# A rounding pass moved to a DMA, a bias column moved from matmul to activation, and a GpSimd wait dropped, in a fused two-layer convolution block

### What does this kernel compute?

```python
def _L0_conv_ref(x, ...):                   # x is _gn(x)
    xh = _conv1x1(x, w_in, b_in)            # 128 -> 256 channels
    pooled = jnp.mean(xh, axis=(2, 3))
    hcx = jax.nn.relu(pooled @ kg_w1.T + kg_b1)
    kernels = (hcx @ kg_w2.T + kg_b2).reshape(b, c, K, K)    # a 3x3 kernel per image and channel
    y = depthwise_conv(xh, kernels, padding=1)
    y = y * jnp.tanh(jax.nn.softplus(y))    # Mish
    return _conv1x1(y, w_out, b_out)        # 256 -> 128 channels
...
x = x + _L0_conv_ref(_gn(x), ...)
x = x + _L1_conv_ref(_gn(x), ...)           # FFT over channels, two 128x128 maps, inverse FFT, ReLU
```

### What was edited?

Four things are changed together.

1. ScalarE no longer rounds x. GpSimd issues a DMA, `high(n)`, that reads strip n of x from device memory and writes it to `hi` as fp16, three strips ahead, as the last whole-strip step of its slot. GpSimd's `cast` waits for it and for the strip itself.
2. The matmul over the last column (L666) goes. A second bias column `beta_last`, the sum of the taps without the right column, is made once per image, and in all tiles but the first and last of an image `mish_conv` makes two passes: columns 0 to 70 with `beta`, column 71 with `beta_last`.
3. GpSimd's slot no longer waits for VectorE's first tap.
4. Small work is moved: on ScalarE `pooled_out`, `layer1_bias` and `kernels_out` go behind `squares_1` and one or two tap products; on GpSimd `pool_bias`, `kernel_bias` and `taps_halves` go behind the first tap sum, and `hidden_low` to the start of the next slot; the third `spread` goes from the first to the second half of strip 15, `tap_matrices` for it behind the fifth tap, and the last `taps_halves` to the start of the next image's strip 0, for which TensorE takes the last three taps of that image's first tile after the output products.

```diff
             def bias_out(i, ps):
...
-                act(spent[:, 0:TAPS], bk[:], ACT.Copy, accum_out=beta[:, i % 2:i % 2 + 1]).then_inc(s_beta, 1)
+                act(spent[:, 0:TAPS], bk[:], ACT.Copy, accum_out=beta[:, i % 2:i % 2 + 1])
+                act(spent[:, TAPS:TAPS + 6].rearrange("p (y x) -> p y x", x=2),
+                    bk[:].rearrange("p (y x) -> p y x", x=3)[:, :, 0:2], ACT.Copy,
+                    accum_out=beta_last[:, i % 2:i % 2 + 1]).then_inc(s_beta, 1)
...
-                act(hi[:, 8 * j:8 * j + 8, :], rows_of(strip(n)), ACT.Copy).then_inc(s_hi, 1)
...
             def mish_conv(n, t):
...
-                act(conv_mish(n, t), conv_out(t), ACT.Mish, bias=beta[:, par:par + 1]).then_inc(s_wa, 1)
+                if edge_tile(n, t):
+                    act(dst, src, ACT.Mish, bias=b0).then_inc(s_wa, 1)
+                else:
+                    act(dst[:, :, 0:CW - 1], src[:, :, 0:CW - 1], ACT.Mish, bias=b0)
+                    act(dst[:, :, CW - 1:CW], src[:, :, CW - 1:CW], ACT.Mish, bias=b1).then_inc(s_wa, 1)
...
-                        else:
-                            mm(o[:, :, CW - 1:CW], vb[:, i % 2, :], valid[:, 1:5, CW - 1:CW], start=False, stop=False)
...
                 conv(n, 0, slice(0, 5))
                 small_0(n)
-                conv(n, 0, slice(5, TAPS))
+                first = n % STRIPS == 0
+                conv(n, 0, slice(5, 6 if first else TAPS))
                 if m >= 0:
                     layer1(m, 0)
                 if n >= 1:
                     product_out(n - 1, 0)
+                if first:
+                    conv(n, 0, slice(6, TAPS))
...
+            def high(n):
+                b, s, j = n // STRIPS, n % STRIPS, n % 4
+                if n >= 3:
+                    eng.wait_ge(s_cv, 2 * (n - 3) + 1)
+                if n >= 4:
+                    eng.wait_ge(s_xm, 3 * (n - 4) + 3)
+                    eng.wait_ge(s_lo, n - 3)
+                eng.dma_start(hi[:, 8 * j:8 * j + 8, :].rearrange("p r c -> p (r c)"),
+                              x[b, :, s * SP:(s + 1) * SP]).then_inc(s_hi[j], 16)
...
+            for n in range(3):
+                high(n)
             cast(0)
             cast(1)
...
             def slot(n):                    # GpSimd
-                eng.wait_ge(s_tap, NB * n + 1)
+                if s == 13 and b < B - 1:
+                    hidden_low(b + 1)
+                if s == 0 and b >= 1:
+                    taps_halves(b, 2)
                 if m >= 1:
                     add(m - 1, 1)
                 if n + 2 < N:
                     cast(n + 2)
+                if n + 1 < N:
+                    tap_add(n + 1, 1)
                 if s == 12 and build:
                     pool_bias(b + 1)
                 if s == 13 and build:
                     kernel_bias(b + 1)
                 if s in (14, 15) and build:
-                    taps_halves(b + 1, 0 if s == 14 else 2)
-                if n + 1 < N:
-                    tap_add(n + 1, 1)
+                    taps_halves(b + 1, s - 14)
                 if m >= 0:
                     add(m, 0)
                 if n + 1 < N:
                     for k in range(2, EXTRA + 1):
                         tap_add(n + 1, k)
+                if n + 3 < N:
+                    high(n + 3)
```

More of the change, by code:

```diff
@@ L58, in sem @@
             return ctx.enter_context(nc.semaphore(name))
-        vectors = sb("vectors", [C, 304])
+        vectors = sb("vectors", [C, 306])
         taken = [0]
@@ L103, in conv_preact_kernel @@
         lb = few(2)
-        beta = few(2)
+        beta, beta_last = few(2), few(2)
         bp = [few(2), few(2)]
@@ L141, in conv_preact_kernel @@
         s_valid = sem("s_valid")
-        s_hi = sem("s_hi")
+        s_hi = [sem(f"s_hi{j}") for j in range(4)]
         s_lo = sem("s_lo")
@@ L223, in conv_out, with edge_tile @@
             return psA[:, t, 0:4 * CW].rearrange("p (r c) -> p r c", c=CW)
+        def edge_tile(n, t):
+            return (n % STRIPS, t) in ((0, 0), (STRIPS - 1, 1))
         def conv_mish(n, t):
@@ L484, in _ @@
             eng.wait_ge(s_zero, 5)
-            cast(0)
-            cast(1)
             stats_group("x", 0, small_bank(0))
@@ L512, in slot @@
                     mish_conv(n - 1, 1)
[L513 to L520, removed]
                 if n >= 2:
@@ L526, in slot @@
                     tap_product(n + 1, 0)
+                if s == 12 and build:
+                    pooled_out(b + 1, small_bank(1))
+                if s == 3 and b >= 1:
+                    layer1_bias(b - 1, small_bank(1))
+                if n + 1 < N:
                     tap_product(n + 1, 1)
+                if s == 13 and build:
+                    kernels_out(b + 1, small_bank(1))
                 mish_conv(n, 0)
@@ L658, in conv @@
                                       start=(tap == ORDER[0] and w is wh and src is hi), stop=(tap == ORDER[-1] and w is wl and r == todo[-1][0]))
[L660 to L665, removed]
-                            mm(o[:, :, CW - 1:CW], vb[:, i % 2, :], valid[:, 1:5, CW - 1:CW], start=False, stop=False)
+                    if tap == ORDER[0] and edge_tile(n, t):
+                        v0 = 0 if s == 0 else 2
+                        mm(o, vb[:, i % 2, :], valid[:, v0:v0 + 4, :], start=False, stop=False)
                     if tap == ORDER[-1]:
@@ L744, in small_0 @@
                 b, s = n // STRIPS, n % STRIPS
-                if 12 <= s and b < B - 1:
+                if 12 <= s < 15 and b < B - 1:
                     eng.wait_ge(s_wa, 2 * n)
@@ L752, in small_0 @@
                         spread(b + 1, 0, small_bank(1))
-                    if s == 15:
-                        spread(b + 1, 2, small_bank(1))
                 if s == 3 and b >= 1:
@@ L778, in small_1 @@
                 b, s = n // STRIPS, n % STRIPS
-                if b < B - 1 and s in (10, 12, 13, 14):
+                if b < B - 1 and s in (10, 12, 13, 14, 15):
                     eng.wait_ge(s_wa, 2 * n + 1)
@@ L786, in small_1 @@
                         bias_rows(b + 1, small_bank(0))
-                    if s == 14:
-                        spread(b + 1, 1, small_bank(0))
+                    if s >= 14:
+                        spread(b + 1, s - 13, small_bank(0))
                 if b >= 1 and s == 1:
@@ L798, in bank_0_free @@
                 eng.wait_ge(s_wa, 2 * n - 1)
+                if s == 0:
+                    eng.wait_ge(s_wt, 3 * b + 3)
                 if b < B - 1:
@@ L977, in slot @@
                     tap_matrices(b + 1, 0, small_bank(1))
-                if s == 15 and build:
-                    tap_matrices(b + 1, 2, small_bank(1))
                 tap(n, 3)
@@ L985, in slot @@
                 side_tap(n, 5)
-                if s == 14 and build:
-                    tap_matrices(b + 1, 1, small_bank(0))
+                if s >= 14 and build:
+                    tap_matrices(b + 1, s - 13, small_bank(0))
                 tap(n, 6)
@@ L1096, in fold_1 @@
                 P.tensor_scalar(lpt[:, i % 2, :], lt[:], st["1"]["r"][:, 0:1], None, ALU.mult).then_inc(s_lpt, 1)
+            def high(n):
[7 more added lines that the diff above has]
+                              x[b, :, s * SP:(s + 1) * SP]).then_inc(s_hi[j], 16)
             def cast(n):
                 j = n % 4
-                eng.wait_ge(s_hi, n + 1)
+                eng.wait_ge(s_hi[j], 16 * (n // 4 + 1))
+                if n < STRIPS:
+                    eng.wait_ge(s_first[n], 16)
+                else:
+                    eng.wait_ge(s_xin[n % 4], 16 * (n // 4 - 3))
                 P.tensor_tensor(lo[:, 8 * j:8 * j + 8, :], rows_of(strip(n)), hi[:, 8 * j:8 * j + 8, :],
```

16 lines of the change are left out of this document (2 added, 14 removed).

### What did one profiled run look like?

One profiled execution on the slowest core, in us unless ns is written; L12 is line 12 of the kernel. 1 busy time (PEld: TensorE's weight loads), 2 busy tenths in 40 slices (PEclk: granted clock), 3 DMA queues, 4 the chain that ended last, 5 costly groups with the idle time before them and its releaser, 6 DMA issues.

```text
span 3895.3 us, 65845 instructions
## 1 busy us (share of the span) xinstructions
PE 3759.3 (97%) x22348; PEld 2259.9 (58%) x22348; DVE 3525.0 (90%) x4778; ACT 3448.4 (89%) x5604; POOL 2632.5 (68%) x2132
## 2 busy tenths in 40 slices
PE   4899999999999999999999999999999999999998
PEld 2555655656555555555556555565655556556554
DVE  5899989899998989989899898998989899899996
ACT  4988999898998989989899998999989999898875
POOL 3456676776767767677777767767677776777763
PEclk8999999999999999999999999999999999999999
DMA  3112333333233333333333332333333233231223
GB/s 139 64 46 85 109 108 110 103 109 114 98 114 103 109 109 105 113 104 109 103 112 111 104 110 102 112 111 103 109 104 113 105 109 111 103 113 71 74 73 124
DMA packets 111292, 401.86 MB, mean 103 GB/s; under 512 B 13232, under 2 KB 14320, under 8 KB 110704
## 3 DMA queue, kind: packets, MB, share of 16 engines
q1 hardware_dynamic: 110960, 397.66, 29.5%
HBM read 263.39 MB, written 134.22 MB: 102 GB/s over the span
## 4 chain that ended last, share of the span: by engine, by line
PE 77%; ACT 7%; POOL 4%; issue 3%; DVE 2%; ACTq 0%; POOLq 0%
PE psA L657 35%; PE psBO L703 19%; PE psL L712 9%; PE psBO L681 2%; PE psBO L683 2%; PE psBO L682 2%; ACT tprod L413 2%; POOL tsum L1110 2%; PE psBO L692 1%; ACT XS L454 1%; PE psBO L694 1%; PE psBO L693 1%; ACT xh L386 1%; PE psA L666 1%; DVE accS L924 1%
## 5 line engine op out<-in xcount | busy, mean ns | idle before, releaser
L657 PE MATMUL psA<-hi,wa 128*128 128x288 f16 (+4 forms) x9792 | 1938.6, 280 | 0.8 <-DVE wtmp L881 0.8
L912 DVE SCALAR_TENSOR_TENSOR accB<-xh,vectors,accB 128x1024 f32<-128x1024 f32 x1280 | 1640.1, 1281 | 0.0
L1110 POOL TENSOR_TENSOR tsum<-tsum,tprod 128x1024 f32<-128x1024 f32 x512 | 1210.6, 2364 | 315.9 <-ACT tprod L413 315.9
L924 DVE SCALAR_TENSOR_TENSOR accS<-side,vectors,accS 128x448 f32<-128x448 f32 x2048 | 1398.6, 683 | 24.1 <-ACT accS L422 14.9
L657 PE MATMUL psA<-lo,wa 128*128 128x288 f16 (+5 forms) x4896 | 1322.0, 280 | 0.0
L657 PEld LDWEIGHTS psA<-hi,wa 128*128 128x128 f16 x9792 | 926.8, 98 | 328.7 <-issue 63.0
L703 PE MATMUL psBO<-wm,woutt 128*128 128x512 f32 x2048 | 963.2, 593 | 3.6 <-DVE X L934 2.1
L1114 POOL TENSOR_TENSOR X<-X,zt 128x512 f32<-128x512 f32 x480 | 612.4, 1276 | 464.3 <-DVE accB L912 394.7
L1102 POOL TENSOR_TENSOR lo<-X,hi 128x1024 f16<-128x1024 f32 x256 | 547.6, 2139 | 359.2 <-ACT hi L371 356.9
L703 PEld LDWEIGHTS psBO<-wm,woutt 128*128 128x128 f32 x2048 | 386.5, 190 | 482.4 <-issue 481.0
L413 ACT ACTIVATE tprod<-xh,vectors 128x1024 f32<-128x1024 f32 x512 | 583.6, 1140 | 31.4 <-POOL tsum L1110 29.4
(11 more groups left out here) (166 smaller groups left out, 3434.6 us busy)
## 6 DMA issues: line engine op xcount, KB each, us to landing
X<-in_x_dram SPq DMA_DIRECT2D x256, 512.0 KB, 3.3
out_dram<-X SPq DMA_DIRECT2D x256, 512.0 KB, 2.6
XS<-in_x_dram SPq DMA_DIRECT2D x240, 512.0 KB, 3.3
X<-in_w_t_dram SPq DMA_DIRECT2D x2, 1152.0 KB, 17.6
w1t<-in_w_t_dram SPq DMA_DIRECT2D x1, 256.0 KB, 2.8
wint<-in_w_in_t_dram SPq DMA_DIRECT2D x1, 128.0 KB, 2.3
woutt<-in_w_out_t_dram SPq DMA_DIRECT2D x1, 128.0 KB, 2.8
wm<-in_cos_m_dram SPq DMA_DIRECT2D x1, 64.0 KB, 4.1
```

The lines of the kernel that those rows point to most:

```text
L657: last = mm(o[:, r:r + q, 0:cols], w, src[:, at:at + q, SIDE + dx - 1:SIDE + dx - 1 + cols], start=(tap == ORDER[0] and w is wh and src is ...
L912: V.scalar_tensor_tensor(out=rows_of(accB[:]), in0=xh[:, 8 * j + dy:8 * j + dy + 8, dx:dx + W], scalar=kk[i % 2][:, TAPS + k:TAPS + k + 1] ...
L924: V.scalar_tensor_tensor(out=side_out(), in0=side[:, 8 * j + dy:8 * j + dy + 8, dx:dx + SIDE], scalar=kk[i % 2][:, k:k + 1], in1=side_out( ...
L1110: P.tensor_tensor(tsum[:], tsum[:], tprod[:], ALU.add).then_inc(s_ta, 1)
```

### How fast was the old version?

| | us |
|---|---|
| median of three runs | 3897.74 |
| lowest and highest | 3896.47, 3899.86 |
| the profiled execution, its own time | 3897.35 |
| its span, first to last instruction | 3895.3 |
| TensorE busy | 3759.3 (97%) |
| VectorE busy | 3525.0 (90%) |
| ScalarE busy | 3448.4 (89%) |
| GpSimd busy | 2632.5 (68%) |

### Did it help?

Run time went down by 2.4%.

The changed kernel takes 3804.19 us (median of four runs, 3803.16 to 3805.73), beside 3898.8 us of the kernel before (median of four runs too): ratio 0.9758, 95% interval 0.9741 to 0.9775. It is 95 us faster. The forecast was 3811 us, and the measured time lies inside its range. The profiled execution took 3804.32 us.

What follows compares the result with a forecast made beforehand. TensorE was taken to bound ordinary slots (14.17 us), VectorE and ScalarE 0.75 us behind. Terms -98 - 42 + 52 + 2 + 3.8 - 4 = -86 us, from 3897.35 to 3811 us; range 3757 to 3870.

Steps and rivals of the forecast that it cites:

- The matmul's price: TensorE, last-column matmul (L666): 0.22 us a tile by its neighbours' starts, 447 tiles, 98 us gained.
- Old waits: TensorE's waits at strips 3, 12 and 13, 2.9 us an image, counted as gone: -42 us.
- new waits: TensorE at strips 12 (1.25 us) and 3 (1.05), plus 1.3 for VectorE meeting GpSimd's add: +52 us.
- c: How long GpSimd is held by issuing the rounding DMA; taken as 1.0 us, between 0.33 and 2.14.
- port meetings: VectorE, late after strips 14 and 15, meets GpSimd's add once per image: 1.3 us, between 0 and two meetings.
- signs of being wrong: Ordinary slots: TensorE's products wait for GpSimd's difference, first taps follow idle time or take up to 2.5 us; or c far from 1.
- the +2 us of the sum: TensorE, split of an image's first tile: a cost of +2 us in the sum.
- The small Mish: ScalarE's second Mish of 4 columns per tile: 0.26 us each, 0.5 a slot, counted at nothing.
- The start: Three early rounding DMAs join the first loads, on the path to the statistics: +3.8 us.
- The ring: GpSimd's 8.14 us of passes, 0.3 of handovers and L: hidden until L = 5.3; slower rival (4030 us), chance 0.13.
- L: Time from the rounding DMA's start to its landing: 3.6 to 5.4 us, taken as 4.3.
- The blocked port: Rival: GpSimd's add blocks VectorE's first tap, slots some 14.0 us, 0.26 of 0.43 lost, 3873 us; chance 0.13.

### Why was the prediction right?

The sum was -86 us, the profiled executions differ by 3897.35 - 3804.32 = 93. The mechanism was right: TensorE sets the ordinary slot, its slot shrinks by the matmul's price, and the DMA stays hidden. How the 93 us divide was partly wrong, and the errors offset each other.

- The matmul's price was read from its neighbours' starts and not from its own 0.18 us, and the slot came out as forecast (13.73 for 13.74). TensorE's busy time in an image fell by 6.23 us; 30 tiles at 0.22 would be 6.6. As time of the kernel it is less than the 98 us of the sum: 74 with the rest of the change in place, 62 alone, because shorter work of TensorE turns into waits at strips that other chains set. The rest of the change stood in the sum with +12 and was worth -18. So one term was 24 us too large and the others together 30 us too small; that the total came this close is luck in this respect.
- Old waits -42, new waits +52. Measured over an image, 2.87 us became 2.60, so the pair is -4 and not +10. Single terms were off: at strip 12 0.73 us for 1.25, because c is 0.59 and not 1.0 (with 0.59 the same sum gives 0.59 + 0.43 - 0.18 = 0.84); at strip 3 1.05, as forecast; at strip 0 0.7 us behind evacuations in place of the 1.3 for port meetings. Taking out the meeting left these 0.7 us where they were, so that step had the wrong cause: by the traces it is the first tile split around the output products. A c far from 1 us was one of the signs of being wrong; 0.59 takes 0.41 x 2 x 14.5 = 12 us from the sum. Counting the old waits as gone also hid how much the orders do: with the old orders (and the rounding on ScalarE) the waits grew to 5.6 us.
- No run shows the +2 us of the sum, for the split of an image's first tile, as a cost on TensorE itself. In the kernel before, a matmul of one kind follows one of another at the usual distance (the four output products at 1492.47 and the next kind at 1494.19: 4 x 0.43 us). What the split costs by the traces is the 0.7 us of waits at strip 0, 0.7 x 14.5 = 10 us.
- The small Mish cost nothing in the ordinary slots of the changed kernel, where ScalarE has 12.75 of 13.73 us, and 0.15 us apiece in ScalarE's stream instead of 0.26. Beside the old rounding pass and the old orders it cost 21 us.
- The start was +5.1 us for +3.8 (first tap 76.9 for 71.8), the first image -6.2 us (229.8 for 236.0 between first taps), where -4 had been counted for its first strips.
- The ring: hidden at L = 4.4, forecast 4.3. The estimate from the first-byte figures of the Trainium skill (page "DMA: Bandwidth & Descriptors", section Specifications) was 3.7; the measurement is 0.7 above it. The rival's mechanism is real: with 5.94 us of flight GpSimd's turn set the ordinary slots, at 14.15 us. The 4% by which that kernel is slower than the one before are mostly the roots.
- The blocked port: in ordinary slots the tap keeps its 1.29 us and GpSimd's add is the one that is held (1454 ns on average for 1276), as the forecast had it.

### What carries over to other kernels?

Price an instruction that you take out of a full stream by the distance of its neighbours' starts, in either direction: a tiny matmul cost more than its duration, a tiny activation less. Where some slots of a loop are set by other engines' chains, shortening the main stream turns into waits there, and an edit that moves those chains, worth little by itself (the rest of the change: 18 us here), decides how much arrives. When a wait changes its name but not the length of the stretch with each reordering, look for the queue that they share; here that points to GpSimd's, which no run has shown.

### What did the runs show of the hardware?

Issuing a DMA cost GpSimd about the same for 32, 64 and 256 KB written (0.55, 0.55 and 0.59 us), while the time to landing was 2.2, 3.0 and 4.4 us: with eight small ones GpSimd's time for the issues (8 x 0.55 us) is twice the time to landing.

In the windows of the changed kernel the granted clock of TensorE stayed at 1.00 beside waits of 1.2 us. In the kernel with eight DMAs TensorE idled 3.33 us at strip 3, until 1599.94, and ran below full clock after it; 0.53 is close to the lower level (1.2 of 2.4 GHz):

```profile
1599.94 0.56 PE L627 MATMUL psA<-vectors,lt 128*128 128x1 f32 x2 [3.33 <-POOL vectors L1039]
```
```profile
1593.90:1598.00 4.10, 2.71 (x17) 1.48 (x16) 4.10 (x7) 3.82 (x7) 3.50 (x12) 1.00 0.60 56
1598.00:1602.00 4.00, 2.06 (x10) 1.45 (x11) 4.00 (x6) 1.35 (x3) 3.35 (x11) 0.62 0.00 0
1602.00:1606.00 4.00, 4.00 (x10) 2.05 (x9) 3.35 (x4) 1.46 (x4) 4.00 (x2) 0.53 0.46 152
```

The same matmuls behind the wait, from the sixth tap of the first tile to the first product of `product_b`, in this kernel and, second pair, in the changed one:

```profile
1600.36 0.40 PE L654 MATMUL psA<-hi,wa 128*128 128x284 f16 x1
...
1607.05 0.38 PE L674 MATMUL psBO<-hi,wb 128*128 128x512 f16 x1
```
```profile
1500.34 0.28 PE L654 MATMUL psA<-hi,wa 128*128 128x284 f16 x1
...
1504.39 0.38 PE L674 MATMUL psBO<-hi,wb 128*128 128x512 f16 x1
```

They take 6.69 us (1600.36 to 1607.05) for 4.05: this wait is paid again, with 2.64 us, in the work that follows it. Over the seventh image TensorE is busy 233.64 us for 227.08 with as many matmuls.
